# A mixer-and-experts layer on one core: the order of work around the attention loop is changed

**Profile.** How to read it: one execution, slowest core, us unless ns; L and a number is a source line. 1 busy time by engine, 2 the same in 40 slices (tenths; PEclk the granted TensorE clock), 3 DMA queues, 4 the chain that set the end, 5 groups by cost and what they waited for, 6 DMA issues and landing times.

```text
span 212.2 us, 4171 instructions
## 1 busy us (share of the span) xinstructions
PE 184.6 (87%) x1499; PEld 130.8 (62%) x1499; DVE 144.3 (68%) x377; ACT 101.0 (48%) x242; POOL 86.2 (41%) x123
## 2 busy tenths in 40 slices
PE   0569999988999969999999989865999997799993
PEld 0456665634666646666666668754999975656662
DVE  3599999733677595769696976899766680254553
ACT  6248486283535240636355354793787763600000
POOL 5366888751002519277769496582020000000000
PEclk9999999999999985999999999999999999999998
DMA  4996795000001000000000000000000000002322
GB/s 146 291 358 123 140 203 90 3 7 8 2 24 35 8 5 1 3 5 0 8 0 3 0 0 5 2 0 0 3 0 0 3 2 0 3 0 99 103 99 99
DMA packets 14181, 9.96 MB, mean 47 GB/s; under 512 B 5560, under 2 KB 14144, under 8 KB 14160
## 3 DMA queue, kind: packets, MB, share of 16 engines
q1 hardware_dynamic: 14128, 9.68, 17.6%
q10 hardware_dynamic: 32, 0.01, 0.0%
HBM read 7.39 MB, written 2.10 MB: 45 GB/s over the span
## 4 chain that ended last, share of the span: by engine, by line
PE 55%; DVE 27%; ACT 7%; issue 4%; DMA 2%; SPq 2%; ACTq 1%; DVEq 0%
PE PS L984 7%; PE PS L744 5%; PE PS L890 5%; PE PS L799 4%; PE PS L843 4%; PE PS L722 4%; PE PS L972 4%; PE PS L817 3%; PE PS L720 3%; PE PS L756 3%; DVE Q L1036 3%; ACT D L537 3%; DVE VM L1013 2%; PE PS L794 2%; PE PS L820 2%
## 5 line engine op out<-in xcount | busy, mean ns | idle before, releaser
L447 POOL TENSOR_TENSOR SM<-SM,neghalf 128x16 f32<-128x16 f32 x8 | 24.5, 3060 | 24.2 <-DVE SM L1167 24.2
L554 ACT COPY HB<-PS 128x272 f32<-128x272 f32 x16 | 6.2, 389 | 24.0 <-PE PS L820 24.0
L843 PE MATMUL PS<-MU,QKT 128*128 128x256 f32 x64 | 15.3, 381 | 0.6 <-ACT QKT L581 0.6
L984 PE MATMUL PS<-QKT,VE 128*128 128x256 f32 x64 | 15.7, 390 | 0.0
L686 PE MATMUL PS<-QKT,WZ 128*64 128x256 f32 x64 | 15.5, 387 | 0.0
L493 ACT COPY QKT<-PS 128x512 f32<-128x512 f32 x16 | 8.8, 587 | 13.8 <-PE PS L676 13.8
L756 PE MATMUL PS<-QKT 32*128 32x128 f32 x256 | 13.4, 300 | 2.1 <-DVE C L1145 2.1
L744 PE MATMUL PS<-QKT,ident 128*128 128x512 f32 x24 | 14.3, 680 | 0.6 <-ACT HB L554 0.6
L1145 DVE TENSOR_TENSOR D<-PS,D 128x1024 f32<-128x1024 f32 x8 | 9.7, 1218 | 7.5 <-PE PS L756 5.3
L720 PE MATMUL PS<-late,identb 128*128 128x512 bf16 x30 | 11.4, 380 | 3.7 <-ACT D L537 2.6
L984 PEld LDWEIGHTS PS<-QKT,VE 128*128 128x128 f32 x64 | 11.6, 189 | 4.2 <-issue 2.5
(11 more groups left out here) (183 smaller groups left out, 474.5 us busy)
## 6 DMA issues: line engine op xcount, KB each, us to landing
X<-in_x SPq DMA_DIRECT2D x8, 256.0 KB, 4.4
C<-in_ctx SPq DMA_DIRECT2D x16, 128.0 KB, 4.0
W<-in_L_ffn_w SPq DMA_DIRECT2D x4, 512.0 KB, 8.7
out<-QKT SPq DMA_DIRECT2D x8, 256.0 KB, 2.1
MROW<-MHL SPq DMA_DIRECT2D x24, 4.0 KB
MU<-in_L_ffn_mu SPq DMA_DIRECT2D x1, 256.0 KB, 4.2
B2R<-in_L_ffn_b SPq DMA_DIRECT2D x16, 16.0 KB, 1.7
GROW<-GHL SPq DMA_DIRECT2D x14, 6.0 KB
```

The source lines that it names most:

```text
L447: pool.tensor_tensor(SM[:, u, 4], SM[:, u, 3], neghalf[:], ALU.pow).then_inc(gn_rs, 1)
L843: mm = pe.matmul(PS[:, 1, c * ES:(c + 1) * ES], XNT[:, b % 2, k, c * P:(c + 1) * P], MU[:, k], start=(k == 0), stop=(k == DC - 1))
L984: mm = pe.matmul(PS[:, 4 + b % 2, c * D:(c + 1) * D], ECT[:, b, k, c * P:(c + 1) * P], SO[:, b % 2, k], start=(k == 0), stop=(k == EC - 1))
```

**Starting point.**

- time before, median of 3 runs: 213.6 us (212.97 to 213.93)
- the profiled execution: 213.93 us, span 212.2 us
- busy over the span: PE 184.6, DVE 144.3, ACT 101.0, POOL 86.2 us
- 50 to 70 us (batch rows 0 to 2): PE busy 19.62 of 20, DVE 13.42, granted clock 1.00
- 76 to 85 us: PE busy 7.06 of 9, DVE 6.36, granted clock 0.62
- 85 to 115 us (loop, three batch rows): PE busy 28.73 of 30, DVE 23.04, ACT 15.16, POOL 20.12, clock 1.00
- 127 to 148 us (routing starts): PE busy 16.11 of 21, DVE 17.93, clock 1.00
- scores of unit 4 start / second value product of the last row starts, on the chain of waits: 62.56 us / 124.33 us
- power of the slot norms (L1096, reciprocal) on the chain of waits: 1.67 us at 72.10 us

**Task.**

```python
x = x + mlstm_attention(layernorm(x), ctx, ctx, ...)   # x, ctx: (8, 256, 256), 8 heads of 32
x = x + soft_moe(layernorm(x), ...)                    # 16 experts x 16 slots
# attention, per batch row and head
csum   = cumsum(log_sigmoid(ftilde));  Dtilde = csum_i - csum_j + itilde_j   (j <= i, else -inf)
D      = exp(Dtilde - rowmax(Dtilde))
C      = q @ k^T * D / TAU
H      = C @ v / (max(|rowsum(C)|, exp(-max_d)) + 1e-6)
out    = layernorm_per_head(H) * gn_w + gn_b
# experts
logits = (xn / |xn| * scale) @ (mu / |mu|)
slot_in = softmax_over_tokens(logits)^T @ xn;  out = softmax_over_slots(logits) @ ffn(slot_in)
```

**Change tried.** GpSimd adds the bias to all eight residuals before its loop, and the head power of a row comes one step earlier in its program. The second gate chain and the scaling of the slot matrix `MU` are cut into pieces and set into other places of VectorE's loop; the factor `scale` goes into `MU`. On VectorE `post_a` of a row moves from behind the even `cmul` and `qf` to ahead of them, and `post_b` from behind the odd `cmul` to ahead of it. On TensorE `scores` go ahead of the arguments, two more argument banks are used in the first units, the products with the carried state stand between the two groups of value products, and the `warm` matmul of every `recon` is left out; three stay at the start.

```diff
-            for b in range(NB):
-                if b >= 2:
-                    head_rs(b - 2)
+            for b in range(4):
                 residual(b)
+            ev(2)
+            for b in range(4, NB):
+                residual(b)
...
+            for b in range(1, NB):
+                if 1 < b < NB - 1:
+                    ev(b + 1)
                 if b >= 4:
                     norm(b - 4)
                 if b >= 2:
                     lnrs(b - 2)
-                if b + 2 < NB:
-                    ev(b + 2)
+                head_rs(b - 1)
...
+            decay(0, 0)
             act.wait_ge(rows_one, 1)
             act.wait_ge(split, 2 * NS)
             for k in range(2):
                 act.dma_start(GROW[NS:KR, k, :], GHL[HPC * k:HPC * k + HPC, 0]).then_inc(rows_in[0], 16)
-            decay(0, 0)
             decay(0, 1)
...
+        def arg_bank(v, half):
+            return {(0, 1): 6, (1, 1): 5}.get((v, half), 4)
...
 def pv(b, c):
+                def carried(hh):
+                    return pe.matmul(PS[:, 6, (2 + hh) * P:(3 + hh) * P], KVS[:, b % 2, hh, :], QF[:, b % 2, hh, :],
+                                     start=(hh == 1), stop=(hh == 0))
                 for hh in range(2):
-                    if c == 1:
-                        mm = pe.matmul(PS[:, 6, (2 + hh) * P:(3 + hh) * P], KVS[:, b % 2, hh, :], QF[:, b % 2, hh, :],
-                                       start=True, stop=False)
+                    if hh == 1 and c == 1:
+                        carried(0)
+                        carried(1).then_inc(ho_ps, 1)
...
 def recon(b, c):
-                if c == 0:
-                    warm(1)
...
             for v in range(NT):
                 b, c = divmod(v, NC)
+                if v + 1 < NT:
+                    scores(v + 1)
+                if v == 0:
+                    pv(b, c)
                 if v + 2 < NT:
                     args(v + 2, 0)
-                if v + 1 < NT:
-                    scores(v + 1)
-                pv(b, c)
+                if v:
+                    pv(b, c)
                 if b >= 1:
                     recon(b - 1, c)
...
                 qf(b)
+                if b == 0:
+                    unit_mu()
+                    gate_rows_b(1)
                 if b == 1:
-                    gate_rows_b(1)
-                if b == 3:
+                    split_rows(1)
+                if b == 2:
                     token_cols(1)
-                if b >= 2:
-                    post_a(b - 2)
                 if b >= 3:
                     lnorm(b - 3)
+                if b >= 2:
+                    post_b(b - 2)
                 cmul(NC * b + 1)
                 if b + 1 < NB:
                     kv(b + 1)
-                if b == 1:
-                    split_rows(1)
-                if b == 2:
-                    unit_mu()
-                if b >= 2:
-                    post_b(b - 2)
+                if b == 0:
+                    gate_rows_c(1)
+                if b >= 2:
                     lstats(b - 2)
-            post_a(NB - 2)
+                if b >= 1:
+                    post_a(b - 1)
             lnorm(NB - 3)
+            post_b(NB - 2)
```

More of the change, by code:

```diff
@@ L452, in norm @@
                 pool.tensor_scalar(SS[:, b, 1], SS[:, b, 0], NORM_FLOOR_SQ, 0.0, ALU.max, ALU.add).then_inc(rn_step, 1)
[L453 to L456, removed]
+                pool.wait_ge(rn_step, b + 1)
+                pool.tensor_tensor(SS[:, b, 3], SS[:, b, 1], neghalf[:, 0:NC], ALU.pow).then_inc(rn_sb, 1)
             def lnrs(b):
@@ L476, in _ @@
                     lnrs(b - 2)
-                if b + 2 < NB:
-                    ev(b + 2)
-            head_rs(NB - 2)
+                head_rs(b - 1)
             norm(NB - 4)
             lnrs(NB - 2)
+            head_rs(NB - 1)
             norm(NB - 3)
-            head_rs(NB - 1)
+            lnrs(NB - 1)
             norm(NB - 2)
-            lnrs(NB - 1)
             norm(NB - 1)
@@ L537, in decay @@
                 act.activation(DEC[b % 2][:, c, half:H:2, :],
-                               PS[:, 6 if v == 0 and half == 1 else 4, :].rearrange("p (h i) -> p h i", h=HPC),
+                               PS[:, arg_bank(v, half), :].rearrange("p (h i) -> p h i", h=HPC),
                                ACT.Exp).then_inc(dec_sb, 1)
@@ L620, in _ @@
                     decay(v + 2, 0)
-                if v == 3:
+                if v == 1:
                     token_rows(1)
@@ L718, in args @@
                     pe.wait_ge(rows_in[b % 2], 16 * (NS + 2) * (b // 2 + 1))
-                pe.wait_ge(dec_sb, k)
-                pe.matmul(PS[:, 4, :].rearrange("p (j i) -> p j i", j=HPC), identb[:],
+                if k == 3:
+                    pe.wait_ge(rowsT_sb, 2)
+                else:
+                    pe.wait_ge(dec_sb, 1 if k == 2 else k)
+                bank = arg_bank(v, half)
+                pe.matmul(PS[:, bank, :].rearrange("p (j i) -> p j i", j=HPC), identb[:],
                           late[:].unsqueeze(1).to_broadcast([P, HPC, P]), start=True, stop=False)
-                pe.matmul(PS[:, 4, :].rearrange("p (j i) -> p j i", j=HPC), GROW[r0:r0 + KR, half, c * P:(c + 1) * P],
+                pe.matmul(PS[:, bank, :].rearrange("p (j i) -> p j i", j=HPC), GROW[r0:r0 + KR, half, c * P:(c + 1) * P],
                           MROW[r0:r0 + KR, HPC * half:HPC * half + HPC, c * P:(c + 1) * P],
@@ L730, in args_direct @@
                     pe.wait_ge(row_step, 7)
-                bank = 6 if half == 1 else 4
+                bank = arg_bank(0, half)
                 pe.matmul(PS[:, bank, :].rearrange("p (j i) -> p j i", j=HPC), identb[:],
@@ L740, in args_direct, with warm @@
                 mm.then_inc(arg_ps, 1)
-            def warm(n):
+            def warm(n, bank):
                 for _ in range(n):
-                    pe.matmul(PS[:, 5, :], ident[:], QKT[:, NT - 1].rearrange("p k n -> p (k n)"), start=True, stop=True)
+                    pe.matmul(PS[:, bank, :], ident[:], QKT[:, NT - 1].rearrange("p k n -> p (k n)"), start=True, stop=True)
             def scores(v):
@@ L788, in pv @@
                     pe.wait_ge(hts_sb, 2 * b)
+                if b == 0 and c == 0:
+                    pe.wait_ge(dec_sb, 2)
                 if c == 1:
@@ L791, in pv @@
                     pe.wait_ge(qf_sb, b + 1)
+                def carried(hh):
+                    return pe.matmul(PS[:, 6, (2 + hh) * P:(3 + hh) * P], KVS[:, b % 2, hh, :], QF[:, b % 2, hh, :],
+                                     start=(hh == 1), stop=(hh == 0))
                 for hh in range(2):
-                    if c == 1:
-                        mm = pe.matmul(PS[:, 6, (2 + hh) * P:(3 + hh) * P], KVS[:, b % 2, hh, :], QF[:, b % 2, hh, :],
-                                       start=True, stop=False)
-                        if hh == 1:
-                            mm.then_inc(ho_ps, 1)
+                    if hh == 1 and c == 1:
+                        carried(0)
+                        carried(1).then_inc(ho_ps, 1)
                     for r in range(HPC):
@@ L800, in pv @@
                                        VE[:, NC * b + c, HPC * hh + r, :], DEC[b % 2][:, c, 2 * r + hh, :],
-                                       start=(c == 0), stop=True)
+                                       start=(c == 0 or hh == 0), stop=(c == 0 or hh == 1))
                 mm.then_inc(hd_ps, 1)
@@ L810, in recon @@
                 if b == 0 and c == 0:
-                    pe.wait_ge(rowsT_sb, 2)
-                if b == 2 and c == 0:
+                    pe.wait_ge(dec_sb, 4)
+                if b == 1 and c == 0:
                     pe.wait_ge(rowsT_sb, 4)
-                if c == 0:
-                    warm(1)
                 for hh in range(2):
@@ L829, in p_xnT @@
                     pe.wait_ge(c_sb, NT)
-                    pe.wait_ge(mu_step, 2)
+                    pe.wait_ge(mu_step, 1 + DC)
                 for k in range(DC):
@@ L897, in rows_transposes @@
                 if g == 1:
-                    pe.wait_ge(hb_sb, NC * 2)
+                    pe.wait_ge(hb_sb, NC)
                 for i in range(3):
@@ L908, in _ @@
             factor(0)
-            pe.wait_ge(rowsT_sb, 2)
-            warm(1)
+            pe.wait_ge(dec_sb, 2)
+            warm(1, 6)
             args(1, 0)
-            warm(1)
             args(1, 1)
@@ L930, in _ @@
                 if v < 2:
-                    warm(1)
-                if v == 5:
+                    pe.wait_ge(dec_sb, 4)
+                    warm(1, 5)
+                if v == 3:
                     rows_transposes(1)
@@ L1060, in gate_rows_b, with gate_rows_c @@
                 dve.tensor_tensor(G[0:GH, g], GT[0:GH], CS, ALU.subtract).then_inc(st, 1)
+            def gate_rows_c(g):
+                st, n = row_step, 8 * g
                 dve.wait_ge(st, n + 5)
@@ L1091, in token_cols, with inverse_mu, unit_mu @@
```

(15 more changed lines are left out.)

**Outcome.** The changed kernel takes 244.8 us against 214.1 us for the kernel before, medians of 12 runs each: it is 31 us slower. The profiled execution took 240.8 us, with a span of 239.0 us.

What follows compares the result with a forecast made beforehand. The prediction took a new ring through `post_a`, the power and `post_b`, 11.2 us a turn, to bound the loop. Start -4.1, six turns +5.6 and tail -0.5 gave +1.0, about 214.6; with a lower clock 215.0 us, range 209.0 to 220.0.

Steps and rivals of the forecast that it cites:

- the last one of the prediction: TensorE's new gaps in the loop: a lower clock there can only add, taking about 214.6 us to 215.0.
- the gain at the start: Ahead of the ring: earlier scores, free argument banks and the cut gate chain bring the second row's odd `cmul` 4.1 us earlier.
- The left-out filler: TensorE's loop: the filler costs 1.13 us a row, so without it a row could shrink from 9.8 to 8.7 us.
- The ring: Loop, odd `cmul` through head copy, `post_a`, power and `post_b` to the next: 11.2 us a turn against 9.8 a row.
- the power: GpSimd's step between `post_a` and `post_b` in the loop: 3.08 us of a turn, hidden before, now mostly exposed.
- the first operation of `post_b`: VectorE, last part of a turn: one of two `post_b` operations, put at 0.7 us each.
- six turns: Loop from the second row's odd `cmul` to the last `cmul`: 67.4 us against 61.8, so +5.6.
- The tail: After the last `cmul`: begins one `post_b` further on but waits for the same powers, -0.5 us.
- The other side of the forecast: Loop: power stays hidden, TensorE paces six rows at 8.7 us, ending near 201, or 208 us; chance of faster 0.30.

**Why the prediction was wrong.**

The forecast was 215 us in a range of 209 to 220; measured were 244.8. The direction was right, the size was not, and the direction does not rest on the clock alone: with the clock held the new order still took 220.3 us, 2.5% more than the kernel before. The step that failed is the last one of the prediction: that a lower clock in TensorE's new gaps "can only add", which it put at 0.4 us of the total. It added about 25. A second term was off as well, the gain at the start: forecast at 4.1 us, it came to 0.25.

- **The main cause.** The new places of `post_a` (ahead of the even product of scores and decay) and of `post_b` (ahead of the odd one) make TensorE wait in the loop, first for 1.32 us near 67 us. The granted clock then falls from 1.00 to 0.50, 1.2 GHz, and stays there for 81 us, to the end of the loop. At that clock TensorE alone needs about 15 us for a batch row that took 9.8 before. That it is the clock is shown by the changed kernel with TensorE's recurring wait filled with matmuls that nobody reads and nothing else altered: the clock stayed at 1.00 to the last odd product, a row took 11.0 us instead of 16.1, and the time was 220.3 us, 24.5 us less. That a wait can bring it about is shown by the kernel with the old places of `post_a` and `post_b` and no filler, 204.7 us: with one added wait of 2.06 us it took 235 to 237 us in three of four executions, and in the profiled one the clock fell inside that wait. The bare count is weaker than the trace, as without the added wait one execution of four took 227.2 us.
- **The left-out filler has a part in it.** With the unread matmul of `recon` put back and the new order kept, the clock still fell, but three times rose again within 3 to 7 us, and the time was 231.4 us. With it left out and the old order kept, the kernel before took 225.5 us (216.6 to 228.5).
- **The ring was forecast nearly rightly.** A turn from one odd product through value products, `recon`, head copy, `post_a`, power and `post_b` to the next was put at 11.2 us, against 9.8 for a row before. At full clock, with the wait filled, it measured 11.0. In part the terms offset each other: from the start of scores to the end of the head copy it took 4.15 us, not 4.4, the power 2.90, not 3.08, but the first operation of `post_b` 1.09, not 0.7. The stretch from the second row's odd product to the last one was put at 67.4 us for six turns (six times 11.2 is 67.2); with the wait filled it took 66.6, between 62.7 before and 91.3 in the changed kernel. So of the 28.6 us lost there, 3.9 are the ring at full clock less what the left-out filler gave back, and 24.7 the clock.
- **The gain at the start was mis-sized:** forecast -4.1 us, measured -0.25. The point of departure was misread: 62.4 us is about where the next scores start (62.2 in the timeline), while the odd product of the second row had already ended at 60.73. And its new end, put at 58.3, came at 60.48. The scores that it multiplies had ended at 57.54; VectorE was still busy with the second gate chain, the first half of which now runs while GpSimd adds the residuals. The chain's third sum, in the timelines of before and after:

```profile
57.81 0.41 DVE L1060 TENSOR_TENSOR G<-GT,RES 32x256 f32<-32x256 f32 x1
```

```profile
49.03 5.90 POOL L408 TENSOR_TENSOR X<-X,GNB 128x512 f32<-128x512 f32 x4
49.64 1.32 DVE L1073 TENSOR_TENSOR G<-GT,RES 32x256 f32<-32x256 f32 x1
```

  The same 32x256 sum takes 0.41 us alone and 1.32 beside GpSimd's additions, each 1.3 to 1.7 us long. Five operations of the chain together took 6.4 us, against 2.5 before. That this is where the gain went is read from the timeline; no run tested it alone. The Trainium skill, page "SBUF — State Buffer", section "SBUF: two separate sides", says that VectorE instructions with two operands in SBUF and GpSimd's that read SBUF lock each other out of a shared port for a whole instruction; the lengthened sum agrees.
- **The tail was about right:** forecast -0.5 us, measured -1.5.
- **The other side of the forecast,** TensorE setting the pace at 8.7 us a row and about 201 us in all, needs the power to stay hidden. With both moves undone and the filler still left out the kernel took 204.7 us, at 9.1 us a row, in three executions of four: what the left-out filler is worth, 8 us, was there to be had, and the two moves of the norm chain gave it away.

The Trainium skill, page "TensorE: Matmul & The Clock Gate", section "Part 1: The HAM clock gate", says that the throttled state is the default and that activity releases it. The traces agree in part. From 60 us to the end of the loop all falls in the traces but one came inside a wait of TensorE of 1.3 to 3.0 us or less than 2 us behind its end. But at 0.50 TensorE was busy 10.00 of 10 us, stretch after stretch, in the kernel with one added wait, and was not released before the loop ended, while other kernels were released within it. Here the measurement decides.

What stays open: why some waits of 1.1 to 1.6 us passed without a fall (1.14 and 1.64 us in the old kernel without its filler, 1.48 us twice in the new order with it); why, with the old order and the filler put back into the changed kernel, the clock fell for some 3 us behind a wait of only 0.34 us; why one execution in four of the kernel with the added wait escaped, and one in four of the same kernel without it did not; and what brings the clock back. Which of the loop's matmuls held the clock was not tried one by one.

**What to carry to other kernels.**

Where TensorE sets the pace and its clock can halve, look at the longest wait that a reordering gives TensorE, and not only at the length of the ring: in this loop a first wait of 1.3 us went with 25 us of loss. The length alone does not decide, as waits of up to 1.6 us passed. A filler is part of the schedule: judge it together with the order around it, since the same matmul cost 8 us with one order and saved 13 with another. Look at the granted clock ahead of the busy share; at half clock an engine looks fully used.

**What was not expected of the hardware.**

- Half clock could last. TensorE's records were busy 74 of 78 us at 0.50 in the changed kernel and 10.00 of 10 us in every stretch of the kernel with one added wait, and in both the clock rose only as the loop ended. With the unread matmul in `recon` it rose again within the loop, mostly after 3 to 7 us. The filler is not the only way back, though: with `post_b` alone put back and no filler, the clock also rose within the loop, after some 27 and 44 us.
- At half clock the batch row cost 15 to 16.1 us with every order of the norm chain that was tried, against 9.1 to 11.0 at full clock: the clock hid the differences between the orders.
- Beside GpSimd's additions a small VectorE sum took 1.32 us instead of 0.41, and a whole stretch of the gate chain 6.4 us instead of 2.5; by the timeline this took back most of what the earlier start should have gained.
